# Two Fourier layers on 256x256 images: mode tensors laid out by channel group, partition splits of 17 and 33, and rows of 8,448 bytes

### What does this kernel compute?

```python
n0 = gn(x)                               # 32 groups of 2 channels, mean and var over H, W
F = rfft2(n0)                            # rows +-16, columns 0..15 are kept
Y = einsum('bixy,ioxy->boxy', F_kept, w) # 64 x 64 complex matrix per mode
x1 = x + silu(irfft2(Y) + n0 @ W_res + b_res)
n1 = gn(x1)
F = rfftn(n1)                            # rows +-16, columns 0..16 are kept
Y = einsum('xyij,bxyj->bxyi', kernel, F_kept)
out = x1 + irfftn(Y)
```

### What was edited?

`y0` is laid out with the channel group first and the real or imaginary part second, so that one load takes a slice of rows for all 128 partitions: 4 loads a sample in place of 16, all at step 5. The stores of `t` are cut into two of 32 partitions and one that holds row 33 of both column blocks. The loads of `p_y` are cut into 16 partitions and 1. In x, the turned x, x1 and the result the run of one partition (8,192 bytes) is followed by 256 unused bytes.

```diff
+PITCH = J * WC * C + 64
-    def load(self, sp, b, tiles):
-        for g in tiles:
-            src = self.y_dram[:, b, :, g]
-            y = self.y[lay.GP * g:lay.GP * g + lay.KYR]
-            for dst, rows in ((0, slice(0, ROWS)), (ROWS, slice(1, 1 + LOW - ROWS)), (LOW, slice(0, ROWS)), (LOW + ROWS, slice(ROWS - 1, ROWS))):
-                sp.dma_start(y[:, dst:dst + rows.stop - rows.start], src[:, :, rows]).then_inc(self.loaded, 16)
+    PIECES = ((0, slice(0, ROWS)), (LOW, slice(0, ROWS)), (ROWS, slice(1, 1 + LOW - ROWS)), (LOW + ROWS, slice(ROWS - 1, ROWS)))
+    def load(self, eng, b, pieces=slice(0, 4)):
+        src = self.y_dram[:, :, b].rearrange("g i y r c -> (g i) y r c")
+        for dst, rows in self.PIECES[pieces]:
+            eng.dma_start(self.y[:, dst:dst + rows.stop - rows.start].rearrange("p r c -> p (r c)"),
+                          src[:, :, rows].rearrange("q y r c -> q y (r c)")).then_inc(self.loaded, 16)
...
-    MODES_IN = {5: (0, 1), 6: (2, 3)}
+    MODES_IN = 5
...
                     for a in range(BLK):
-                        sp.dma_start(t_dram[b][:, BLK * n + a], ts[RP * a:RP * a + ROWS, n % 2]).then_inc(t_stored[n % 2], 16)
+                        sp.dma_start(t_dram[b][0:ROWS - 1, BLK * n + a], ts[RP * a:RP * a + ROWS - 1, n % 2]).then_inc(t_stored[n % 2], 16)
+                    sp.dma_start(t_dram[b][ROWS - 1, BLK * n:BLK * (n + 1)], ts[ROWS - 1:P:RP, n % 2]).then_inc(t_stored[n % 2], 16)
...
                 first = lay.GP * g + lay.KY * i
-                eng.dma_start(self.y[first:first + lay.KY, samples].rearrange("p b r c -> p b (r c)"),
-                              self.y_dram[i, samples, :, g].rearrange("b y r c -> y b (r c)")).then_inc(loaded, 16)
+                for ky in (slice(0, lay.KY - 1), slice(lay.KY - 1, lay.KY)):
+                    eng.dma_start(self.y[first + ky.start:first + ky.stop, samples].rearrange("p b r c -> p b (r c)"),
+                                  self.y_dram[i, samples, ky, g].rearrange("b y r c -> y b (r c)")).then_inc(loaded, 16)
...
-    y0 = scratch("y0", [RI, B, L0.KY, L0.NG, ROWS, L0.CG])
+    y0 = scratch("y0", [L0.NG, RI, B, L0.KY, ROWS, L0.CG])
-    x1 = scratch("x1", [B, PER, P, J, WC * C])
+    x1 = scratch("x1", [B, PER, P, PITCH])[:, :, :, 0:J * WC * C].rearrange("b n p (j w) -> b n p j w", j=J)
...
+    pad = lambda a, n: np.pad(a.reshape(a.shape[:n] + (-1,)), [(0, 0)] * n + [(0, PITCH - J * WC * C)])
+    x, xt = pad(x, 3), pad(xt, 3)
...
-    out = nc.dram_tensor("out", (B, PER, P, J, WC * C), F32, kind="ExternalOutput").ap()
+    out = nc.dram_tensor("out", (B, PER, P, PITCH), F32, kind="ExternalOutput").ap()
```

More of the change, by code:

```diff
@@ L629, in __init__ @@
         self.tick = t.sem("g_tick")
-    LOADS = 4
-    def load(self, sp, b, tiles):
-        lay = self.lay
+    PIECES = ((0, slice(0, ROWS)), (LOW, slice(0, ROWS)), (ROWS, slice(1, 1 + LOW - ROWS)), (LOW + ROWS, slice(ROWS - 1, ROWS)))
+    LOADS = len(PIECES)
+    def load(self, eng, b, pieces=slice(0, 4)):
         if not is_first(b):
-            sp.wait_ge(self.summed, lay.RR * HALF * b)
-        for g in tiles:
-            src = self.y_dram[:, b, :, g]
-            y = self.y[lay.GP * g:lay.GP * g + lay.KYR]
-            for dst, rows in ((0, slice(0, ROWS)), (ROWS, slice(1, 1 + LOW - ROWS)), (LOW, slice(0, ROWS)), (LOW + ROWS, slice(ROWS - 1, ROWS))):
-                sp.dma_start(y[:, dst:dst + rows.stop - rows.start], src[:, :, rows]).then_inc(self.loaded, 16)
+            eng.wait_ge(self.summed, self.lay.RR * HALF * b)
+        src = self.y_dram[:, :, b].rearrange("g i y r c -> (g i) y r c")
+        for dst, rows in self.PIECES[pieces]:
+            eng.dma_start(self.y[:, dst:dst + rows.stop - rows.start].rearrange("p r c -> p (r c)"),
+                          src[:, :, rows].rearrange("q y r c -> q y (r c)")).then_inc(self.loaded, 16)
     def round(self, b, half, r):
@@ L654, in tensor @@
         lay = self.lay
-        pe.wait_ge(self.loaded, 16 * self.LOADS * lay.NG * (b + 1))
+        pe.wait_ge(self.loaded, 16 * self.LOADS * (b + 1))
         free = lay.NG * (self.round(b, half, r) + 1) - 4
@@ L731, in pixels0 @@
     TSLOTS, LAG = 8, 2
-    MODES_IN = {5: (0, 1), 6: (2, 3)}
+    STORES = 16 * (BLK + 1)
+    MODES_IN = 5
     with Tiles(nc, "b") as t:
@@ L801, in t_store @@
                     for a in range(BLK):
-                        sp.dma_start(t_dram[b][:, BLK * n + a], ts[RP * a:RP * a + ROWS, n % 2]).then_inc(t_stored[n % 2], 16)
+                        sp.dma_start(t_dram[b][0:ROWS - 1, BLK * n + a], ts[RP * a:RP * a + ROWS - 1, n % 2]).then_inc(t_stored[n % 2], 16)
+                    sp.dma_start(t_dram[b][ROWS - 1, BLK * n:BLK * (n + 1)], ts[ROWS - 1:P:RP, n % 2]).then_inc(t_stored[n % 2], 16)
                 def u_load(b, w):
-                    sp.wait_ge(t_stored[0], 16 * (PER * b + UNIT * (w + 1)))
-                    sp.wait_ge(t_stored[1], 16 * (PER * b + UNIT * (w + 1)))
+                    sp.wait_ge(t_stored[0], STORES * (PER * b + UNIT * (w + 1)) // 2)
+                    sp.wait_ge(t_stored[1], STORES * (PER * b + UNIT * (w + 1)) // 2)
                     if w == 0 and not is_first(b):
@@ L827, in body @@
                             load(v, ahead)
-                        if s in MODES_IN and new is not None:
-                            G.load(sp, new, MODES_IN[s])
+                        if s == MODES_IN and new is not None:
+                            G.load(sp, new)
                         if not (first and n == 0):
@@ L832, in body @@
                         xt_next(b, n, 1)
-                G.load(sp, 0, range(0, lay.NG, 2))
+                G.load(sp, 0, slice(0, 2))
                 for m in range(TSLOTS):
@@ L902, in _ @@
             def _(act):
-                G.load(act, 0, range(1, lay.NG, 2))
+                G.load(act, 0, slice(2, 4))
                 G.first_scalar(act)
@@ L916, in t_copy @@
                     if not (isinstance(n, int) and n < 2):
-                        act.wait_ge(t_stored[s % 2], 16 * PER * b + 16 * UNIT * half + 32 * (s // 2))
+                        act.wait_ge(t_stored[s % 2], STORES // 2 * PER * b + STORES // 2 * UNIT * half + STORES * (s // 2))
                     nc.scalar.activation(ts[:, s % 2], tp[:], ACT.Copy).then_inc(t_copied, 1)
@@ L1064, in tensor @@
             pe.wait_ge(self.cleared, 1)
-            pe.wait_ge(self.loaded[0], 16 * RI * lay.NG)
+            pe.wait_ge(self.loaded[0], 16 * 2 * RI * lay.NG)
         else:
-            pe.wait_ge(self.loaded[1], 16 * RI * lay.NG)
+            pe.wait_ge(self.loaded[1], 16 * 2 * RI * lay.NG)
         free = lay.NG * (self.round(b, half, r) + 1) - 4
@@ L1205, in build @@
     t1 = scratch("t1", [B, ROWS, W, C])
-    y0 = scratch("y0", [RI, B, L0.KY, L0.NG, ROWS, L0.CG])
+    y0 = scratch("y0", [L0.NG, RI, B, L0.KY, ROWS, L0.CG])
     y1 = scratch("y1", [RI, B, L1.KY, L1.NG, ROWS, L1.CG])
-    x1 = scratch("x1", [B, PER, P, J, WC * C])
-    by_row = lambda a: a.rearrange("i b y g r c -> (i b) y g r c")
+    x1 = scratch("x1", [B, PER, P, PITCH])[:, :, :, 0:J * WC * C].rearrange("b n p (j w) -> b n p j w", j=J)
     with Tiles(nc, "k") as t:
@@ L1226, in build @@
             forward0(nc, d, L0, k, arena, x, x_loaded, d["x"], spectrum, sq, wt)
-            mix_modes(nc, L0, "m0", k, sq, spectrum, by_row(y0), wt)
+            mix_modes(nc, L0, "m0", k, sq, spectrum, y0.rearrange("g i b y r c -> (i b) y g r c"), wt)
         with Tiles(nc, "x1") as tx:
@@ L1232, in build @@
                         t1.rearrange("b r (v p) c -> b v p r c", p=P), spectrum, sq)
-                mix_modes(nc, L1, "m1", k, sq, spectrum, by_row(y1), Weights1(nc, d["w1"]))
+                mix_modes(nc, L1, "m1", k, sq, spectrum, y1.rearrange("i b y g r c -> (i b) y g r c"), Weights1(nc, d["w1"]))
             pixels1(nc, L1, k, Stream(tx, x1), 0, y1, out)
@@ L1255 @@
         d[n] = nc.dram_tensor(f"in_{n}", a.shape, mybir.dt.from_np(a.dtype), kind="ExternalInput").ap()
-    out = nc.dram_tensor("out", (B, PER, P, J, WC * C), F32, kind="ExternalOutput").ap()
-    build(nc, d, out)
+    out = nc.dram_tensor("out", (B, PER, P, PITCH), F32, kind="ExternalOutput").ap()
+    d["x"] = d["x"][:, :, :, 0:J * WC * C].rearrange("b n p (j w) -> b n p j w", j=J)
+    d["xt"] = d["xt"][:, :, :, 0:J * WC * C].rearrange("b n p (a j w) -> b n p a j w", a=BLK, j=J)
+    build(nc, d, out[:, :, :, 0:J * WC * C].rearrange("b n p (j w) -> b n p j w", j=J))
     r = run_bass_kernel_spmd(nc, [maps], core_ids=[0])
-    out = np.asarray(r.results[0]["out"]).reshape(B, PER, P, J, WC, C)
+    out = np.asarray(r.results[0]["out"]).reshape(B, PER, P, PITCH)[:, :, :, :J * WC * C].reshape(B, PER, P, J, WC, C)
     return np.ascontiguousarray(out.transpose(0, 3, 2, 1, 4, 5)).reshape(B, H, W, C)
```

### What does the profiler show before the change?

The page is one execution under the profiler, slowest core; times in us unless marked ns, Lnnn a source line. Parts: engine busy times, 40 slices in busy tenths (PEclk is TensorE's granted clock), DMA queues, the critical chain, the costliest instruction groups (busy, mean ns, idle before and its releaser), DMA issues. The chain is left out here.

```text
span 2629.5 us, 55250 instructions
## 1 busy us (share of the span) xinstructions
PE 2181.4 (83%) x22630; PEld 1421.2 (54%) x22630; DVE 1442.6 (55%) x1213; ACT 1132.5 (43%) x1697; POOL 900.1 (34%) x388
## 2 busy tenths in 40 slices
PE   5999997368998988899898989985372999999994
PEld 1565566356676766767676666764231444433341
DVE  5887785345655656465564656653231544454442
ACT  6787683145645556465564646551110111101110
POOL 5786682025544445455454545560000000000000
PEclk8999997578999999999899999995555555555555
DMA  9998896268989989899898989995725999999998
GB/s 391 347 359 322 303 357 248 70 227 340 384 316 365 392 294 397 337 370 362 329 389 316 400 323 375 389 392 184 238 96 202 405 425 426 426 426 426 425 426 377
DMA packets 186200, 892.41 MB, mean 339 GB/s; under 512 B 34198, under 2 KB 57528, under 8 KB 101336
## 3 DMA queue, kind: packets, MB, share of 16 engines
q1 hardware_dynamic: 177288, 886.13, 85.9%
q10 hardware_dynamic: 8656, 2.57, 0.4%
HBM read 598.41 MB, written 290.20 MB: 338 GB/s over the span
## 5 line engine op out<-in xcount | busy, mean ns | idle before, releaser
L951 POOL TENSOR_TENSOR b_x<-b_x,b_sl 128x1024 f32<-128x1024 f32 x256 | 603.2, 2367 | 763.6 <-DMA b_x<-in_x 429.2
L970 DVE TENSOR_REDUCE b_part<-b_q 128x64 f32<-128x1024 f32 x256 | 499.3, 1961 | 151.0 <-ACT b_q L911 146.7
L884 PEld LDWEIGHTS b_z<-k_wscaled,b_xt 128*128 128x128 f32 x4096 | 566.7, 200 | 23.3
L884 PE MATMUL b_z<-k_wscaled,b_xt 128*128 (+1 forms) x4096 | 567.5, 284 | 0.0
L1105 PE MATMUL p_z<-p_g,k_inv_h 33*128 33x512 f32 x1024 | 475.0, 1090 | 96.3 <-DVE x_x L1181 94.9
L1181 DVE TENSOR_TENSOR x_x<-x_x,p_z 128x1024 f32<-128x1024 f32 x256 | 308.2, 1220 | 400.5 <-DMA x_x<-x 206.4
L934 ACT ACTIVATE b_sl<-b_z 128x512 f32<-128x512 f32 x512 | 303.2, 595 | 429.2 <-PE b_z L884 378.3
L680 DVE SCALAR_TENSOR_TENSOR b_g<-b_g,k_signs,b_pg 34x512 fp32r<-34x512 f32 x256 | 188.9, 751 | 342.2 <-ACT b_g L675 339.3
L703 PE MATMUL b_z<-b_g,k_inv_h 98*128 98x512 f32 x512 | 258.8, 505 | 103.5 <-ACT b_sl L934 81.3
L1105 PEld LDWEIGHTS p_z<-p_g,k_inv_h 33*128 33x128 f32 x1024 | 146.2, 314 | 339.4 <-DVE x_x L1181 222.0
L1086 ACT ACTIVATE p_g<-p_pg 128x512 f32<-128x512 f32 x128 | 76.0, 597 | 581.9 <-PE p_pg L1078 499.1
(11 more groups left out here) (72 smaller groups left out, 1347.0 us busy)
## 6 DMA issues: line engine op xcount, KB each, us to landing
w_arena<-in_x SPq DMA_DIRECT2D x128, 1024.0 KB, 6.2
b_xt<-in_xt SPq DMA_DIRECT2D x256, 512.0 KB, 12.1
b_x<-in_x SPq DMA_DIRECT2D x128, 1024.0 KB, 11.8
x<-b_x SPq DMA_DIRECT2D x128, 1024.0 KB, 14.0
x_x<-x SPq DMA_DIRECT2D x128, 1024.0 KB, 22.1
out<-x_x SPq DMA_DIRECT2D x128, 1024.0 KB, 24.1
m_w<-in_w SPq DMA_DIRECT2D x17, 1024.0 KB, 6.3
t<-b_ts SPq DMA_DIRECT2D x256, 66.0 KB
```

The source lines that it names most:

```text
L884: mm = nc.tensor.matmul(z[:, i % 2, c * P:(c + 1) * P], xt[:, m % TSLOTS, j, c * P:(c + 1) * P], k["wscaled"][:, b], start=False, stop=Tru ...
L951: nc.gpsimd.tensor_tensor(here, here, sl[:, J * a:J * (a + 1)], ALU.add).then_inc(added, 1)
L970: nc.vector.tensor_reduce(part[:, BLK * (s % SUB) + a], q[:, a].rearrange("p j (w c) -> p c (j w)", c=C), AX.X, ALU.add).then_inc(reduced, 1)
```

### How long did it take before?

| what | value |
|---|---|
| time, median of 3 runs | 2632.01 us (2630.93 to 2642.23) |
| the profiled execution | 2631.27 us, span 2629.5 us |
| TensorE busy | 2181.4 us (83%), granted clock 0.782 on average |
| VectorE, ScalarE, GpSimd busy | 55%, 43%, 34% |
| bytes moved | 892.41 MB, 339 GB/s over the span |
| chunk loads and stores of 1 MB, each kind | 128 (x twice, x1 once each way, result) |
| modes to `p_y` | 4 loads of 70.1 KB, 4 of 490.9 KB |
| modes to `b_y` | 128 loads of 2 to 66 KB |

### What happened to the run time?

New time over old: 0.9281, so faster.

The changed kernel takes 2445.7 us (median of 4 executions, 2441.36 to 2448.6) against 2633.22 us for the kernel before in the same comparison: ratio 0.9281, 95% interval 0.9253 to 0.9308. That is 187.5 us less. The forecast was 2516 us with a range down to 2470.

The account below looks back on a forecast made before the run. The prediction took transfers as the limit in two stretches, the last with full DMA engines at 419 GB/s. It summed 2632 - 71 (hole before the last stage) - 45 (layer 0 mode loads) = 2516 us, range 2470 to 2560.

Parts of the forecast that it names:

- The mode loads of `pixels0`: Layer 0's pixel stage: four whole-partition loads for sixteen leave some 8 us a sample; seven samples, less TensorE's limit, 45 us gained.
- The pitch: Runs 8,448 bytes apart: no row prices it, engines full at 419 GB/s either way; zero, give or take 20 us.
- The hole before the last stage: Second layer's 17-partition mode loads hold SyncE 68.14 us at about 26 GB/s; full flow at 1941 instead of 2012, 71 us gained.
- the two 15 us windows at the loads: Behind layer 0's mode loads, DMA share 0.82 and 0.64: 15 x (0.18 + 0.36), some 8 us of full flow a sample.
- The stores of 33 partitions: Stores of t, if they too sit on few engines: perhaps some us gained, not in the sum.
- two more issues a chunk: Extra issues for each chunk, claimed to cost nothing.
- The feared 5% of slower transfers: Pitch slows 1 MB transfers some 5% in two stages: 950 us become 1,070, time 2,640 us; chance of slower 0.03.

### Why the forecast of 2516 us was 70 us too high

The main cause: transfers that ran on few of the 16 DMA engines. The mode loads of `pixels0` ran on two engines and the mode loads of `pixels1` on one, and the queue of all other transfers stood behind them. The forecast read this for `pixels1` and not for `pixels0`. With the mode loads of `pixels0` put back alone into the changed kernel the time was 2543.33 us, 100 us more by ratio (the time over that of the kernel before, measured side by side, times 2632 us); the kernel before with only the loads of 17 partitions cut to 16 and 1 took 71 us less. These two make 171 us of the 189 us that the change gave by ratio. Of the 100, 62 are shown to be the few engines: they came back when only the loads were cut in two, 32 for 16. The other 38 lie with the number of loads, their issuing and the layout, undivided. The pitch and the stores of `t` add some 15 us each, each uncertain by 9 to 11 us.

**The hole before the last stage: right in mechanism, and near in size with some luck.** The forecast read 26 GB/s as one engine of 16 and priced the gain at 71 us. The stage fell from 738.6 to 666.1 us, and to 666.0 us with that one part of the change alone. From 1925 to 1995 us the trace of the kernel before has a DMA share of 0.06 to 0.07 and 26 to 29 GB/s. The Trainium skill states the rule in "DMA: Bandwidth & Descriptors", section "Why a DMA increments its semaphore by 16 and not by 1": a transfer is spread over the largest number of engines up to 16 that divides the slowest dimension of both of its sides. For 17 partitions that is one, and the trace agrees. Three readings behind the 71 us were off. Seven chunks of x1 stood behind the slow loads and not nine; the nine had been issued ahead of them, at 1892.19 us. The stage had moved 17.3 MB by 2012 us (121 us at 143 GB/s) and not 19. And the forecast let the cut loads pass at full flow, but from 1808 to 1824 us the changed kernel moves 127 GB/s, 2.0 MB in 16 us that would be 5 us at 426 GB/s. The last costs 11 us, the bytes not yet moved give back 4, and what else brought the sum within 1.5 us of the measured 72.5 stays open.

**The mode loads of `pixels0`: right place, mis-sized; this is the step that failed.** The forecast took 45 us for them, 8 us in each of seven samples less 12 us for TensorE; putting them back cost 100, of it 82.9 in `pixels0` (11.8 a sample) and 15.0 before its first pixel. Three things were missed.

- The forecast summed the DMA share lost in the two 15 us windows at the loads only, 8 us a sample. The half of a sample with those loads shrank by 12.9 us (86.66 to 73.79). Over 105 us around the loads (1211 to 1316 us before, 1138 to 1243 after) the shares, times 15 us, add up to 93.3 us before and 104.7 after, 11.4 more: 9.6 in the two windows at the loads, where the full share reads 1.02 and not 1.00, and 1.8 in the five around them. A whole sample fell from 157.3 to 141.8 us with the same 143 to 144 us of DMA busy time in it: the gain was idle DMA time of the sample, which a view of the whole period would have given.
- It reduced the gain because TensorE was 90% busy. But the busy 1092.47 us lie below even the 1111.9 us that the stage now takes, so they never were the floor. And the holes had inflated them: after 3.64 us of idleness the granted clock stood at 0.50, and the busy time in `pixels0` went from 1092.47 to 1051.42 us for the same 9,307 matmuls once the holes were gone, with the mean clock up from 0.94 to 0.98.
- It counted seven samples and left out the first one, whose loads nothing hides: the stretch up to the first pixel matmul went from 48.2 to 33.3 us.

The reason for the holes was read in the forecast as the time that SyncE spends on sixteen loads. With the loads put back the share inside the second batch is 0.16 at 58 GB/s, two engines. With each load cut in two of 16 partitions, 32 in all, 62 of the 100 us came back, so the few engines were the larger part of it, and count, issuing and layout together the lesser, 38 us. The rule of the Trainium skill cited above ("DMA: Bandwidth & Descriptors", section "Why a DMA increments its semaphore by 16 and not by 1") gives two for these loads, since their slowest dimension in memory is the real and imaginary part; the trace agrees with its 0.16 and 58 GB/s.

**The stores of 33 partitions: named, priced at "some us" and left out of the sum.** Putting them back cost 17 us by ratio, with 11 us of uncertainty, and `pixels0` was 13.5 us longer, or 0.1 us a chunk. On how many engines such a store runs was not shown. The forecast counted two more issues a chunk for nothing; there is one more (three stores for two), and what it costs by itself was not tried.

**The pitch: zero within 20 us was the forecast, and a gain of 15 to 20 us the result.** Taken out of the changed kernel it cost 15 us, and `pixels0` was 15 us longer; put alone into the kernel before it gave 20 us, some 11 of them there. In the last stage, where the engines move 426 GB/s with and without it, it changed nothing. Why it helps was not tried. The feared 5% of slower transfers did not come, and its price did not follow either: 5% of the forecast's 950 us of full flow is 48 us and not 120, which makes about 2564 us and not 2640.

The sum of the parts by ratio, 100 + 71 + 17 + 15 = 203 us, is 14 us over the 189 us that the ratio 0.9281 gives, within the uncertainty of four differences. Against the forecast, 55 of the 70 us missed are the mode loads, and the stores of `t` and the pitch are the rest.

### What carries over to other kernels?

Look for stretches in which the DMA share is a small fraction such as 0.06 or 0.12 while the queue holds its issuer for ten or more us: that is a transfer on one or two engines, and everything behind it in the same queue waits. Cut it into pieces whose outermost dimension, on both sides, has a large divisor up to 16: with 16 in place of 17, and 16 in place of 2, the runs gained 71 and 62 us. The four mode loads of the changed kernel have 8 outermost in memory ((g i) in the diff) and kept the DMA share at 1.02 and 1.03; whether 16 would do better was not tried. With 32 small loads a sample the kernel was 38 us slower than with these four, which speaks for few large loads, though the layout differed too. Price such a hole over the whole period in which it recurs (length of the period less its DMA busy time), not over the windows where it is seen.

### What did the runs show that was not expected?

- Loads of 16 partitions with runs of 4,224 bytes keep the DMA engines full and yet move little: 123 GB/s at a share of 1.04 in the changed kernel, 132 GB/s at 1.05 in the kernel before with the split alone, where 1 MB transfers move 422 to 426 GB/s. Spreading the load over the engines gave about five times the 26 GB/s of one, not sixteen; it took the hole away all the same. Why it is not more was not tried.
- 256 unused bytes behind each run of 8,192 are worth 0.6 to 0.75% here, though every transfer moves the same bytes in the same pieces. With and without it in the changed kernel the traces differ by 15 us in `pixels0`, where loads and stores of several tensors mix, and by nothing in `pixels1`.
- The 26 GB/s of a single engine is its full pace, 1/16 of the 426 GB/s of the last stage, although only 17 partitions were written. Sixteen engines writing 16 partitions reached 123 to 132 GB/s together, some 8 each.
